# A fused attention block on one core: the first batch's maxima products once instead of twice, products of neighbouring pairs ahead of both masks, another order of steps

**Profiler page.** How to read it: one execution, slowest core, us unless ns; L and a number is a source line. 1 busy time by engine, 2 the same in 40 slices (tenths; PEclk the granted TensorE clock), 3 DMA queues, 4 the chain that set the end, 5 groups by cost and what they waited for, 6 DMA issues and landing times.

```text
span 243.8 us, 5849 instructions
## 1 busy us (share of the span) xinstructions
PE 224.8 (92%) x2321; PEld 149.4 (61%) x2321; DVE 168.3 (69%) x263; ACT 137.4 (56%) x268; POOL 108.9 (45%) x90
## 2 busy tenths in 40 slices
PE   6899988999697998999999999999999999999982
PEld 2488865665475655756766567558765565585651
DVE  7578969920599988567897739758965795941224
ACT  2513623467462275588715886795058648759930
POOL 7645998926430540043083152491590025299000
PEclk9999999999769999999999999999999999999998
DMA  5994500555025000002557000016034200001102
GB/s 179 352 357 164 134 1 1 168 193 167 0 66 195 5 3 3 5 3 70 192 175 239 28 3 8 0 50 205 8 103 155 95 8 3 1 8 46 43 3 86
DMA packets 15791, 21.49 MB, mean 88 GB/s; under 512 B 2068, under 2 KB 9236, under 8 KB 15764
## 3 DMA queue, kind: packets, MB, share of 16 engines
q1 hardware_dynamic: 14704, 19.54, 24.1%
q10 hardware_dynamic: 868, 1.05, 1.4%
q0 software_dynamic: 192, 0.52, 1.0%
HBM read 6.16 MB, written 2.10 MB: 34 GB/s over the span
## 4 chain that ended last, share of the span: by engine, by line
PE 64%; DVE 18%; SPq 6%; issue 5%; ACT 2%; DMA 1%; POOL 1%; ACTq 0%; DVEq 0%; POOLq 0%
PE ring_ps L459 14%; DVE rowmax L755 10%; PE ring_ps L570 8%; PE ring_ps L542 8%; PE ring_ps L525 7%; PE ring_ps L506 7%; SPq L400 6%; PE ring_ps L477 5%; PE ring_ps L469 3%; PE ring_ps L486 3%; PE ring_ps L604 3%; PE ring_ps L516 3%; DMA stack_k<-parts 1%; PE ring_ps L609 1%; DVE parts L730 1%
## 5 line engine op out<-in xcount | busy, mean ns | idle before, releaser
L755 DVE TENSOR_REDUCE rowmax<-ring_ps 128x2 f32<-128x1024 f32 (+3 forms) x86 | 86.2, 1040 | 21.1 <-PE ring_ps L477 20.4
L867 ACT ACTIVATE probs<-ring_ps 128x512 f32<-128x512 f32 x160 | 83.6, 613 | 24.4 <-PE ring_ps L477 18.9
L542 PE MATMUL ring_ps<-stack_k,stack_q 62*128 62x512 f32 (+3 forms) x320 | 49.5, 383 | 3.3 <-DVE rowmax L755 1.7
L477 PE MATMUL ring_ps<-ident_bf,masks 64*128 64x64 bf16 (+1 forms) x704 | 46.7, 209 | 0.0
L570 PE MATMUL ring_ps<-stack_q,stack_k 64*128 64x128 f32 (+3 forms) x256 | 38.6, 366 | 2.9 <-DVE by_sin L732 1.7
L459 PE MATMUL ring_ps<-probs,vaug 128*17 128x256 f32 (+3 forms) x528 | 37.6, 426 | 1.0 <-ACT probs L867 0.5
L542 PEld LDWEIGHTS ring_ps<-stack_k,stack_q 62*128 62x128 f32 x320 | 26.9, 195 | 12.4 <-issue 7.0
L477 PEld LDWEIGHTS ring_ps<-ident_bf,masks 64*128 64x128 bf16 x704 | 21.5, 97 | 17.1 <-issue 10.0
L570 PEld LDWEIGHTS ring_ps<-stack_q,stack_k 64*128 64x128 f32 x256 | 21.0, 188 | 11.0 <-issue 8.3
L459 PEld LDWEIGHTS ring_ps<-probs,vaug 128*17 128x17 f32 x528 | 14.2, 97 | 21.8 <-issue 16.3
L506 PE MATMUL ring_ps<-xnT,wqk_sb 128*128 128x512 f32 x96 | 24.7, 402 | 2.3 <-DVE wqk_sb L712 1.1
(11 more groups left out here) (87 smaller groups left out, 271.0 us busy)
## 6 DMA issues: line engine op xcount, KB each, us to landing
stack_q<-parts SPq DMA_DIRECT2D x48, 128.0 KB, 2.6
stack_k<-parts SPq DMA_DIRECT2D x42, 128.0 KB, 2.6
probs<-factors SPq DMA_DIRECT2D x2, 1024.0 KB, 9.7
out<-result SPq DMA_DIRECT2D x8, 256.0 KB, 2.3
xbuf<-x SPq DMA_DIRECT2D x3, 512.0 KB, 8.2
xbuf<-x SPq DMA_DIRECT2D x2, 256.0 KB, 3.0
probs<-wqk ACTq DMA_DIRECT2D x2, 256.0 KB, 6.3
stack_k<-parts POOLq DMA_DIRECT2D x4, 128.0 KB, 3.8
```

The costliest lines, as they stand in the source:

```text
L477: return pe.matmul(diagonal[:, :, half * ROWS:(half + 1) * ROWS], masks[rows, of_maxima, half, :], own, start=False, stop=(half == 1))
L542: pe.matmul(ps[:, s * width:(s + 1) * width], qk[b % 2][0][rows, h // SIDES, tile * P:(tile + 1) * P], qk[b % 2][1][rows, h // SIDES, 0:wi ...
L755: dve.tensor_reduce(of_both, keys, AX_X, ALU.max).then_inc(taken[kind], 2)
L867: act.activation(probs[:, chunk % PROB_SLOTS, :], ps[:, :], ACT.Exp, scale=float(HD) ** -0.5).then_inc(taken[kind], 1)
```

**Starting point.**

- median of three runs: 244.04 us (243.12 to 245.1)
- profiled execution, its own time: 245.58 us
- span of the profiled execution, first to last instruction: 243.8 us
- mean granted TensorE clock in it: 0.982

**Reference program.**

```python
xn = layernorm(x)
q, k, v = split(xn @ Wqkv.T + bqkv)            # to heads
q, k = rope(q), rope(k)
att = softmax(where(causal, q @ k.T / sqrt(16), -inf))
s = (att @ v) @ Wo.T + bo
g = silu(einsum('btd,rde->bte', xn, factors) / sqrt(8) + bias)
out = x + s * g
```

**Modification.** Five things change together.

1. REPEAT is 1 for all batches: the 64 matmuls that repeated batch 0's maxima products are gone, and each pair goes from one set of products to its masks.
2. In 42 places (JOINED) two pairs that are neighbours in PE's order are taken together: products of the first, products of the second, masks of the first, masks of the second. The bodies of the two former branches become maxima_products, maxima_masks, score_products and score_masks, with the same waits. Eight of the 42 joins lie ahead of scores 0.20, 34 from there on; a pair joined across kinds is possible (maxima 0.28 with scores 0.12).
3. The beginning. The two loads of the raw query and key weight are issued by SP right behind x, ahead of the tables, the factors and the other weights. One of the DVE's four fills of stack_q comes after stats. split 0 stands ahead of centre and normalise, keep_warm (five matmuls without use) ahead of turn_x 0.0 instead of behind turn_x 0.1. The first two project_qk are made as one step: products of the high parts as soon as those are there, then the low part of the weight, then the low part of xn.
4. The end. The last group's value products are cut in three: those of the first two key tiles need only 38 of the batch's 40 exponentials. begin_o 0 and 1 move behind them, the halves run staggered, and the last addition of half 0 goes to POOL.
5. All times of the plan are new, and with them the order of steps. Orders that matter below:
   - ACT: high 0.1 stands behind turn_x 1.0 and ahead of turn_x 1.1; before it stood behind first_shift 0.0. high 1.0 stands behind scores 0.9 and project_vg 1.2; before it stood behind turn_x 1.1. high 1.1 stands behind scores 0.21; before behind scores 0.19 and ahead of shift 0.1.
   - SP: stack 0.2, 0.3, 1.0, 1.1; before 1.0, 1.1, 0.2, 0.3.
   - POOL: low 0.1 behind bias_vg 0.0 and ahead of gate 0.0; low 1.0 behind rotate 1.1; gate 3.0 behind project_o 2.0 and 2.1, before ahead of them.
   - PE: project_vg 0.3, maxima 0.0, 0.2, turn_x 1.0, maxima 0.4, turn_x 1.1, maxima 0.6 to 0.10, project_qk 1.0, project_vg 1.0, first_shift 0.0, project_qk 1.1, maxima 0.12, 0.14, project_vg 1.1, maxima 0.16 to 0.22, scores 0.0, 0.2, shift 0.0, scores 0.4 to 0.8, project_qk 1.2, project_vg 1.2, project_qk 1.3, maxima 0.24, scores 0.10, project_vg 1.3, maxima 0.26, 0.28, scores 0.12, values 0.0, maxima 0.30. Before, turn_x 1.0 and 1.1 stood ahead of maxima 0.0, and maxima 0.24 to 0.46 stood together behind turn_o 0.0 (with scores 0.18 behind the first).
   - DVE: maxima 0.0, 0.2, turn_x 1.0, maxima 0.4, turn_x 1.1 and so on; project_qk 1.2, centre 2.0, project_qk 1.3, maxima 0.24 behind shift 0.0; project_qk 2.0 between maxima 1.4 and 1.6, before behind 1.6.

From batch 1's second half on, the order is the same but for neighbours changing places. The diff, without the lists of times, the list JOINED and the bodies that only move:

```diff
-REPEAT = (2, 1, 1, 1)
+EARLY_FILLS = 3
+REPEAT = (1, 1, 1, 1)
...
+END = (("end_values", 0), ("end_values", 1), ("end_turn_o", 0), ("end_values", 2), ("end_take", 0), ("end_take", 1),
+       ("end_turn_y", 0), ("begin_o", 0), ("end_turn_o", 1), ("project_o", 0), ("end_turn_y", 1), ("end_add", 0),
+       ("begin_o", 1), ("project_o", 1), ("end_add", 1), ("store", 0), ("store", 1))
...
-    steps += [(UNITS * B + n, (kind, b, half)) for n, (kind, half) in enumerate((
-        ("begin_o", 0), ("begin_o", 1), ("end_values", 0), ("end_values", 1), ("end_take", 0), ("end_take", 1),
-        ("end_turn_o", 0), ("end_turn_o", 1), ("end_turn_y", 0), ("end_turn_y", 1),
-        ("project_o", 0), ("store", 0), ("project_o", 1), ("store", 1)))]
+    steps += [(UNITS * B + n, (kind, b, i)) for n, (kind, i) in enumerate(END)]
...
+PAIRED = ("maxima", "scores")
+JOINED = (("maxima", 0, 8), ("maxima", 0, 16), ("maxima", 0, 20), ("maxima", 0, 28), ("maxima", 0, 42),
...
+PE_KINDS = RING_KINDS + ("keep_warm", "values", "begin_o", "end_values")
...
+    pairs_done, joined = set(), {}
+    of_pe = [step for step in steps if step[0] in PE_KINDS and not (step[0] in PAIRED and step[2] % 2)]
+    for step, following in zip(of_pe, of_pe[1:]):
+        if step[0] in PAIRED and following[0] in PAIRED and step not in pairs_done and step in JOINED:
+            joined[step] = following
+            pairs_done.add(following)
...
-        s_last_result = sem("last_result_ready")
+        s_last_result = [sem(f"last_result_ready{i}") for i in range(2)]
...
+            raw = wqk.rearrange("(k p) n -> p k n", p=P)
+            for u in range(UNITS):
+                sp.dma_start(raw_qk[:, :, 2 * P * u:2 * P * (u + 1)], raw[:, :, 2 * P * u:2 * P * (u + 1)]
+                             ).then_inc(s_wqk[u], 16)
...
-                        sp.wait_ge(s_last_result, i + 1)
+                        sp.wait_ge(s_last_result[i], 1)
...
-        def value_products(pe, ps, b, group, start, end):
-
-            for j in range((end - 1) // P + 1):
+        def value_products(pe, ps, b, group, start, end, tiles=range(QT)):
+
+            for j in tiles:
...
-                                   start=(j == 0), stop=((j + 1) * P >= end))
+                                   start=(j == 0), stop=(j == end // P - 1))
...
+                elif step == ("project_qk", 0, 0):
+                    first = [(ring_bank((kind, 0, n)), slice(n * P, (n + 1) * P)) for n in range(2)]
+                    wait_bank(pe, (kind, 0, 1))
+                    pe.wait_ge(s_split_high, count("split", 0, 0))
+                    for ps, columns in first:
+                        for k in range(KC):
+                            pe.wait_ge(s_high_x, k + 1)
+                            pe.matmul(ps, wqk_sb[:, 0, k, columns], xnT[:, 0, k, :], start=(k == 0), stop=False)
+                    pe.wait_ge(s_split, count("split", 0, 0))
+                    for ps, columns in first:
+                        for k in range(KC):
+                            pe.matmul(ps, wqk_sb[:, 1, k, columns], xnT[:, 0, k, :], start=False, stop=False)
+                        for k in range(KC):
+                            pe.wait_ge(taken["turn_x"], k + 1)
+                            mm = pe.matmul(ps, wqk_sb[:, 0, k, columns], xnT[:, 1, k, :], start=False,
+                                           stop=(k == KC - 1))
+                        mm.then_inc(done_pe[kind], 1)
+                elif kind == "project_qk" and step != ("project_qk", 0, 1):
...
+                elif kind in PAIRED and i % 2 == 0 and step not in pairs_done:
+                    mask_of = {"maxima": maxima_masks, "scores": score_masks}
+                    both = {"maxima": maxima_products, "scores": score_products}[kind](pe, step)
+                    if step in joined:
+                        second = joined[step]
+                        both_second = {"maxima": maxima_products, "scores": score_products}[second[0]](pe, second)
+                    mask_of[kind](pe, both).then_inc(done_pe[kind], 2)
+                    if step in joined:
+                        mask_of[second[0]](pe, both_second).then_inc(done_pe[second[0]], 2)
...
                     if i == 0:
+                        pe.wait_ge(taken["scores"], B * GROUPS * EXP_CHUNKS - 2)
+                        value_products(pe, end_bank(0), b, GROUPS - 1, 0, T // 2, range(QT // 2)
+                                       ).then_inc(done_pe[kind], 1)
+                    elif i == 1:
+                        value_products(pe, end_bank(1), b, GROUPS - 1, T // 2, T, range(QT // 2))
+                    else:
                         pe.wait_ge(taken["scores"], B * GROUPS * EXP_CHUNKS)
-                    value_products(pe, end_bank(i), b, GROUPS - 1, i * T // 2, (i + 1) * T // 2
-                                   ).then_inc(done_pe[kind], 1)
+                        value_products(pe, end_bank(1), b, GROUPS - 1, T // 2, T, range(QT // 2, QT)
+                                       ).then_inc(done_pe[kind], 1)
...
+        def end_add(eng, b, i):
+
+            eng.wait_ge(taken["project_o"], count("project_o", b, i))
+            eng.tensor_tensor(result[:, i], result[:, i], xbuf[:, b % X_SLOTS, 2 * i:2 * i + 2, :], ALU.add
+                              ).then_inc(s_last_result[i], 1)
...
-            for i in range(FILLS):
+            for i in range(EARLY_FILLS):
...
+                elif kind == "late_fill":
+                    fill(dve, 0, 0, i)
...
                         tiles = slice(2 * i, 2 * i + 2)
                         dve.tensor_tensor(result[:, i], out_ps, gate[:, b % 2, tiles, :], ALU.mult
                                           ).then_inc(taken[kind], 1)
-                        dve.wait_ge(taken[kind], n)
-                        dve.tensor_tensor(result[:, i], result[:, i], xbuf[:, b % X_SLOTS, tiles, :], ALU.add
-                                          ).then_inc(s_last_result, 1)
+                elif kind == "end_add" and i == 1:
+                    end_add(dve, b, i)
...
-            for u in range(UNITS):
-                act.dma_start(raw_qk[:, :, 2 * P * u:2 * P * (u + 1)], raw[:, :, 2 * P * u:2 * P * (u + 1)]
-                              ).then_inc(s_wqk[u], 16)
...
+                elif kind == "end_add" and i == 0:
+                    end_add(pool, b, i)
```

More of the change, by code:

```diff
@@ L177 @@
-    (("stats", 0, 0.116), ("rstd", 0, 0.347), ("centre", 0, 1.505), ("normalise", 0, 1.873), ("turn_x", 0, 1.889),
-     ("turn_x", 1, 1.893), ("project_qk", 0, 1.955), ("project_qk", 1, 1.956), ("rotate", 0, 1.968),
-     ("project_qk", 2, 2.353), ("project_qk", 3, 2.373), ("rotate", 1, 2.377), ("high", 0, 2.604), ("low", 0, 2.622),
-     ("stack", 0, 2.808), ("stack", 1, 2.812), ("high", 1, 2.973), ("stack", 2, 2.976), ("project_vg", 0, 3.087),
-     ("project_vg", 1, 3.160), ("low", 1, 3.180), ("project_vg", 2, 3.635), ("stack", 3, 3.637),
-     ("project_vg", 3, 3.979), ("bias_vg", 0, 4.029), ("shift", 0, 4.138), ("gate_tanh", 0, 4.224),
-     ("gate", 0, 4.576), ("shift", 1, 5.443), ("turn_y", 0, 6.911), ("turn_y", 1, 7.281), ("project_o", 0, 7.521),
-     ("project_o", 1, 7.525), ("store", 0, 14.532), ("store", 1, 18.124)),
@@ L185 @@
-    (("stats", 0, 3.589), ("rstd", 0, 3.775), ("centre", 0, 3.880), ("normalise", 0, 3.944), ("turn_x", 0, 4.099),
-     ("turn_x", 1, 4.103), ("project_qk", 0, 4.139), ("project_qk", 1, 4.387), ("rotate", 0, 4.391),
-     ("high", 0, 4.604), ("low", 0, 4.665), ("stack", 0, 5.056), ("stack", 1, 5.060), ("project_qk", 2, 5.405),
-     ("project_qk", 3, 5.409), ("rotate", 1, 5.502), ("high", 1, 5.507), ("stack", 2, 5.720),
-     ("project_vg", 0, 6.075), ("project_vg", 1, 6.241), ("low", 1, 6.250), ("project_vg", 2, 6.273),
-     ("stack", 3, 6.441), ("shift", 0, 6.821), ("project_vg", 3, 6.845), ("bias_vg", 0, 7.026),
-     ("gate_tanh", 0, 7.288), ("gate", 0, 7.312), ("shift", 1, 7.399), ("turn_y", 0, 7.875)))
@@ new lines @@
+    (("stats", 0, -4.096), ("rstd", 0, -2.960), ("centre", 0, -2.228), ("normalise", 0, -1.626),
+     ("turn_x", 0, 0.673), ("turn_x", 1, 0.737), ("project_qk", 0, 0.916), ("project_vg", 0, 1.021),
+     ("project_qk", 1, 1.180), ("project_vg", 1, 1.207), ("project_qk", 2, 1.430), ("project_vg", 2, 1.469),
+     ("project_qk", 3, 1.521), ("rotate", 0, 1.573), ("high", 0, 1.584), ("project_vg", 3, 1.612),
+     ("rotate", 1, 1.665), ("stack", 0, 1.687), ("low", 0, 1.816), ("stack", 1, 1.830), ("high", 1, 1.962),
+     ("bias_vg", 0, 2.014), ("low", 1, 2.041), ("gate_tanh", 0, 2.133), ("shift", 0, 2.248), ("stack", 2, 2.308),
+     ("stack", 3, 2.449), ("gate", 0, 2.482), ("shift", 1, 2.999), ("turn_y", 0, 4.391), ("turn_y", 1, 4.886),
+     ("project_o", 0, 5.088), ("project_o", 1, 5.783), ("store", 0, 10.880), ("store", 1, 13.736)),
@@ new lines @@
+    (("stats", 0, -0.683), ("rstd", 0, 0.425), ("centre", 0, 1.512), ("normalise", 0, 1.645), ("turn_x", 0, 1.751),
```

(21 more changed lines are left out.)

143 lines of the change are left out of this document (71 added, 72 removed).

**Predicted.** PE bounds the kernel from 85 us on; in the first batch the DVE stands idle some 15 us. Gains of 0.8 + 6.5 + 1.5 + 1.3 = 10.1 us from 245.58 give 235.5, scaled to 234.0 us, range 229.5 to 240.5.

**Effect.** Change in run time: -2.8%.

The changed kernel takes 237.32 us as the median of four runs (237.16 to 237.44), the kernel before, on the same chip, 244.12 us (four runs, 243.12 to 245.1): a ratio of 0.972, 95% interval 0.968 to 0.976. The forecast was 234.0 us, its range 229.5 to 240.5. The profiled execution took 237.23 us, with a span of 235.4 us where before had 243.8.

The account below looks back on a forecast made before the run.

Parts of the forecast that it names:

- The order of the first batch: First batch, to 85.06 us: the DVE's idle time falls from 14.9 to 8.4 us, gaining 6.5 us.
- The stack wait: The DVE's 9.20 us wait at project_qk 1.2 goes; rival: it returns at project_qk 2.2, 238.6 to 243.2 us, chance 0.17.
- The list of idle times: DVE, first batch: about 3 us behind shift 0.0, 1.2 behind values 0.0, 0.8 small change; 5 us at full clock.
- One fall that hurts: First batch: one spell at 1.2 GHz, between maxima 0.16 and shift 0.0, costing 3.4 us, half of 6.82.
- the two places named: Where PE has little work: maxima 0.16 to shift 0.0 (2.4 of 5.5 us), maxima 0.36 to 1.4 (4.6 of 11).
- The stage's own sum: First batch: 8.4 us of DVE idle time left, 5 at full clock and 3.4 from one clock fall.
- The scale: Whole kernel: median 0.6% below the profiled execution, so 235.5 us is forecast as 234.0 us.
- the beginning: Up to the DVE's first work after project_vg: gain 0.8 us, from -0.5 to 1.5.
- The joins: Joined pairs on PE: 0.09 us saved for each of 42, taken as 1.5 us; rival that they give nothing, 0.07.
- The end: Last scores' products to the last DVE instruction: 10.4 us becomes 9.1, gaining 1.3 us, from 0 to 2.4.
- the clock holds: Rival, first batch: no clock fall, PE's work being spread out; 3.4 us more gained, 230.6 us, chance 0.22.
- nothing comes of it: Rival, first batch: the DVE's idle time only changes its cause; some 10 us come back, 244 us, chance 0.08.

Follow-up runs that it names:

- the kernel with both fillers: The changed kernel with products of maxima 0.16 to 0.22, 0.38 to 0.46 and 1.0 to 1.4 made twice (32 matmuls more): 234.0 us, 0.956.
- the changed kernel repeated: The changed kernel measured again in the second set, without any edit: 237.64 us, 0.975 of the kernel before.
- The exchange of the units: The kernel before with high, low and stack of batch 0's second unit and batch 1's first unit swapped, products still twice: 241.86 us, 0.992.
- the three edits together: The kernel before with those units swapped, project_qk 1.2 and 1.3 ahead of project_vg 1.2 and 1.3, and maxima 0.24 to 0.34 mixed in: 241.39 us, 0.990.

**Why the prediction was right, and which terms were off.**

**The order of the first batch: right, short by 1.3 us.** The stack wait went and did not come back in batch 1; project_qk 2.0 came at 77.85 us, within the 75 to 79 forecast, and the first maxima at 31.05 us for 31.25. The list of idle times is best read in the kernel with both fillers, at full clock, where the DVE is idle for 44.91 - 38.14 = 6.8 us, forecast 5. The 3 us behind shift 0.0 are there (1.62 and 1.31), and the 1.2 us behind values 0.0 too (1.26). What the list left out is the copy of the row maxima through ACT: 1.40 us ahead of shift 0.0 and 0.44 ahead of first_shift 0.0, together 1.8 us. The larger of these waits was in before's total of 14.9 us, but in no item of what remains; the timeline of before's DVE has it:

```profile
51.67 0.68 DVE L765 SCALAR_TENSOR_TENSOR shift<-ring_ps,shift 4x512 fp32r<-4x512 f32 x1 [2.02 <-ACT shift L880]
```

**The clock: the place was right, the count and the price were not.** "One fall that hurts" became two, in the two places named, 3.41 and 10.24 us long. Within the stage they cost the difference of the two idle sums: 47.80 - 38.28 = 9.5 us here, 6.8 at full clock, so 2.7 us. But the stage is cut at an instruction of the DVE, and PE carries its delay past the cut. The rest, which runs at full clock in both, lasts 143.89 us here and 142.95 in the kernel with fillers, and the whole difference lies ahead of project_qk 2.2: 18.88 us from the cut to there (78.85 to 97.73), against 17.91 (75.50 to 93.41), with 17.93 and 16.96 us of PE work. So the two falls cost some 3.7 us, where 3.4 was forecast for one and 6.8 for two: the count and the price missed in opposite directions, which was luck. This compares two kernels, and across sets; with the changed kernel repeated on the same chip the same two differences are 3.3 and 0.6 us, and the kernel with fillers by itself took 232.9 us at a clock of 1.000 and 236.8 at 0.981, which is 3.9 too. If PE alone set the pace, 13.65 us at half the clock would cost 6.8; that it was less fits the DVE, which was busy for 8.89 of the second stretch's 10.24 us. The stage's own sum, 8.4 us idle, missed by 1.8 - 0.7 = 1.1 us; the DVE's own work, 38.28 us for the 38.1 counted, is the other 0.2.

**The scale.** Before's profiled execution, 245.58 us, had a fall of the clock; the middle ones of its later runs had a short one or none (the medians of the first three sets, 243.12, 244.18 and 243.95 us, had clocks of 1.000, 0.995 and 0.993). I scaled the sum by 0.6% as if every execution after were like the median, but all four runs after had low clocks (0.970 to 0.978). That is 1.5 of the 3.3 us by which 237.3 exceeds 234.0; the terms make the other 1.8: 1.3 in the first batch, 0.5 at the end, 0.1 in the rest, less 0.2 at the beginning. For the same reason the 5.17 us of the first batch in the table hold two falls after against one before. No trace shows the kernel before at full clock.

**The joins: right in kind, and the number by luck.** The rest gained 1.37 us for 1.5. In the experiments the joins save 1.95; of that, 0.94 went to PE's delay from the falls, and the new order gave 0.33 (145.26 less 144.93). A join saves 0.057 us, for the 0.09 that I took from the earlier trace rows as the upper price; PE's busy time fell by 2.7 us, of which 0.7 came back as waits. The Trainium skill's TensorE: Matmul & The Clock Gate, section "The mechanism", lets a weight load overlap running matmuls only where the row group differs. The trace doesn't agree with this here, and the trace decides. The timelines of PE and of PEld after, 84.0 to 84.7 us, show a joined pair:

```profile
84.05 0.48 PE L550 MATMUL ring_ps<-stack_q,stack_k 64*128 64x512 f32 x2
84.37 0.40 PE L521 MATMUL ring_ps<-stack_k,stack_q 62*128 62x512 f32 x2
```

```profile
84.14 0.19 PEld L521 LDWEIGHTS ring_ps<-stack_k,stack_q 62*128 62x128 f32 x2
84.61 0.17 PEld L502 LDWEIGHTS ring_ps<-ident_bf,masks 64*128 64x128 bf16 x8 [0.28 <-issue]
```

The first products run on rows 0 to 63 and on rows 64 to 127 at once, from 84.05 us. The second products' weights, for the same rows, are loaded from 84.14 us, and these products start at 84.37. The masks' weights are loaded only at 84.61 us, 0.24 us behind the start of the products ahead of them. So of the two steps from products to masks a join leaves one. Why the masks' weights wait and the products' weights don't was not tried.

**The end: right in kind, 0.8 us for 1.3.** The timeline of PE after shows what I left out.

```profile
224.05 1.71 PE L484 MATMUL ring_ps<-probs,vaug 128*17 128x256 f32 x32 [0.68 <-ACT probs L942]
...
226.05 0.84 PE L484 MATMUL ring_ps<-probs,vaug 128*17 128x256 f32 x16
...
230.38 0.97 PE L494 MATMUL ring_ps<-wo_sb,yT 128*128 128x256 f32 x6 [0.22 <-DVE yT L762]
```

Even 38 of 40 exponentials are not there when PE arrives (0.68 us), a wait that begin_o covered before. begin_o is off this wait but not off the path: its first half (227.07 us, 0.95 us) stands ahead of transposes that start at 227.86 us, though ACT had copied their input by 227.35.

**The rivals.** That the clock holds would have been 230.6 us; the kernel that holds it by filler gives 232.4 to 232.9 us in its three runs at 0.999 and above, some 2 us more, which is about what the shift waits (1.8) and the end (0.5) were short by. That the wait only changes its cause ("nothing comes of it") did happen when only some of the parts were done, as the 7.70 and 5.23 us of the experiments show; it doesn't in the whole. What gains in the first batch is therefore no one edit. The exchange of the units gives 2.1 us. That the rest comes from maxima spread among project_vg, project_qk and values, so that DVE and PE wait for each other in small pieces, is argued from the waits and not shown: in traces at full clock the first batch lasts 49.05 us with the exchange alone, 48.23 with the three edits together, and 44.91 in the changed kernel with fillers. The 3.3 us between the last two, which also differ in joins and in products made twice, were not taken apart; turn_x 1.0 and 1.1 standing behind the first maxima is one part of the order that was not tried.

**What to carry to other kernels.**

A wait for a DMA that ends last can hide a wait for PE's own order: ask what is late next, and expect little from removing one of them alone. A stage that is cut at one engine's instruction can hide the delay of another: look at what that engine still has to do behind the cut. Where two engines take turns, spread the work that feeds the second among the long blocks of the first; and where an engine at the edge of running dry loses its clock, work without use can be worth more than its removal (here 32 matmuls for 3.6 us, with the clock full in three of six runs). Make the forecast on executions of one clock, and say how many runs have it.
